# The bias of a recurrence: a one-row product on TensorE, or a scalar per partition in DVE's addition

## The diff under test

The product of the bias row with a row of ones, which opened each px bank, is gone, and the product with `w_state` opens the bank instead. The step's addition becomes one instruction with two additions, its scalar being the bias column of `cols0`. The bias row's tile and its load go too.

```diff
-        b_state = sb("b_state", 1, D)
...
-                             (rows0, "rows0"), (b_state[:], "b_state"), (w_op[:], "w_op"), (w_router[:], "w_router"),
+                             (rows0, "rows0"), (w_op[:], "w_op"), (w_router[:], "w_router"),
...
-        N_EARLY, N_MOE, N_LATE = 8 * 16, 2 * 16, 13 * 16
+        N_EARLY, N_MOE, N_LATE = 7 * 16, 2 * 16, 13 * 16
...
-                pe.matmul(PX[c % 2][:], b_state[:], ones[:].unsqueeze(1).broadcast_to([1, B, P]), start=True,
-                          stop=False, skip_group_check=True)
                 pe.matmul(PX[c % 2][:], w_state[:], xnT[:, c].rearrange("p b t -> p (b t)"),
-                          start=False, stop=True, skip_group_check=True).then_inc(px_ready, 1)
+                          start=True, stop=True, skip_group_check=True).then_inc(px_ready, 1)
...
-                nc.vector.tensor_tensor(now, now, prev, ALU.add).then_inc(chain_sum, 1)
+                nc.vector.scalar_tensor_tensor(out=now, in0=now, scalar=cols0[:, 0:1], in1=prev, op0=ALU.add,
+                                               op1=ALU.add).then_inc(chain_sum, 1)
```

More of the change, by code:

```diff
@@ L1807 @@
                            a["L0_ffn_ln2_b"]], 1),
-        "b_state": a["L0_attn_b_state"][None, :],
         "rows0": rows(a["L0_ffn_in_proj_b"], a["L0_ffn_out_proj_b"], a["L0_attn_b_gate"]),
```

## What the kernel has to compute

```python
px = jnp.einsum('btc,dc->btd', x, W_state) + b_state
g = jax.nn.sigmoid(jnp.einsum('btc,dc->btd', x, W_gate) + b_gate)

def step(state, inp):
    p_t, g_t = inp
    state = jnp.tanh(p_t + state)
    return (state, g_t * state)
...
xn = _layernorm(x, axis=-1)
s = _L0_attn_ref(xn, ...)            # the recurrence above
g = _silu(_L0_ffn_ref(xn, ...))      # attention within each token's group, top 2 of 8 experts
x = x + s * g
xn = _layernorm(x, axis=-1)
s = _L1_attn_ref(xn, ...)            # 16 heads of 64
g = _silu(_L1_ffn_ref(xn, ...))
x = x + s * g
```

## Baseline

| what | value |
|---|---|
| time, median of 3 (lowest, highest) | 475.57 us (470.7, 475.94) |
| the profiled execution: its own time / its span | 476.2 us / 474.4 us |
| PE busy | 399.2 us (84%) |
| DVE busy | 288.3 us (61%) |
| ACT busy | 224.3 us (47%) |
| POOL busy | 159.6 us (34%) |
| tanh of the steps (L1200), one | 178 ns, 512 times, 91.2 us in all |
| idle of DVE before the steps' addition (L1742) | 83.0 us, of it 79.3 us until the tanh |
| idle of ACT before the steps' tanh | 132.7 us, of it 128.3 us until the addition |
| mean granted TensorE clock | 0.948 |

### One profiled run, no edit

The page is one execution under the profiler, slowest core; times in us unless marked ns, Lnnn a source line. Parts: engine busy times, 40 slices in busy tenths (PEclk is TensorE's granted clock), DMA queues, the critical chain, the costliest instruction groups (busy, mean ns, idle before and its releaser), DMA issues.

```text
span 474.4 us, 13523 instructions
## 1 busy us (share of the span) xinstructions
PE 399.2 (84%) x5364; PEld 299.1 (63%) x5364; DVE 288.3 (61%) x1125; ACT 224.3 (47%) x908; POOL 159.6 (34%) x201
## 2 busy tenths in 40 slices
PE   3666299997896999999787799999899889969975
PEld 1225267664575676677656668687788756768865
DVE  2685758777546655568767777665757225717271
ACT  1333464547443655456447437474633532622512
POOL 4197713162401844034401404360324400320650
PEclk9956789999897999999899999999999999999989
DMA  7910000000000000000025537153443630371611
GB/s 207 396 49 1 2 0 0 2 1 1 0 3 0 0 2 2 0 1 1 3 46 134 140 47 164 15 128 55 102 82 91 96 86 0 93 113 39 139 41 35
DMA packets 44051, 27.46 MB, mean 58 GB/s; under 512 B 35411, under 2 KB 40532, under 8 KB 43476
## 3 DMA queue, kind: packets, MB, share of 16 engines
q1 hardware_dynamic: 43988, 26.60, 24.2%
HBM read 17.16 MB, written 9.44 MB: 56 GB/s over the span
## 4 chain that ended last, share of the span: by engine, by line
PE 45%; DVE 20%; issue 18%; ACT 9%; POOL 5%; DMA 2%; SPq 0%; DVEq 0%; ACTq 0%; POOLq 0%
PE bank L706 9%; PE bank L716 8%; PE bank L809 5%; DVE bank L1742 4%; PE bank L900 4%; PE bank L889 3%; ACT state L1200 3%; PE bank L829 3%; PE bank L644 2%; DVE x L1552 2%; POOL sums_words L575 2%; PE bank L650 2%; DVE x L1286 2%; PE bank L858 2%; PE bank L870 2%
## 5 line engine op out<-in xcount | busy, mean ns | idle before, releaser
L1200 ACT ACTIVATE state<-bank 128x4 f32<-128x4 f32 x512 | 91.2, 178 | 132.7 <-DVE bank L1742 128.3
L1742 DVE TENSOR_TENSOR bank<-bank,state 128x4 f32<-128x4 f32 x511 | 84.5, 165 | 83.0 <-ACT state L1200 79.3
L575 POOL TENSOR_TENSOR sums_words<-sums_words,own_token 128x512 f32<-128x512 f32 x32 | 32.4, 1044 | 152.6 <-DVE sums_words L1609 152.6
L706 PE MATMUL bank<-hnT,w 128*128 128x512 f32 x128 | 67.3, 640 | 7.4 <-ACT hg_words L1102 7.3
L716 PEld LDWEIGHTS bank<-w,hg_words 128*128 128x128 f32 x512 | 62.7, 193 | 15.5 <-issue 14.9
L809 PE MATMUL bank<-xn2T,w_qkv 128*64 128x128 f32 x1024 | 60.6, 278 | 7.5 <-ACT heads_words L1114 3.8
L809 PEld LDWEIGHTS bank<-xn2T,w_qkv 128*64 128x64 f32 x1024 | 57.0, 139 | 14.2 <-DVE xn_tok L1619 7.8
L716 PE MATMUL bank<-w,hg_words 128*128 128x128 f32 x512 | 63.0, 276 | 0.4 <-ACT hg_words L1102 0.4
L1102 ACT ACTIVATE hg_words<-bank 128x256 f32<-128x256 f32 x128 | 48.0, 382 | 22.7 <-PE bank L706 22.4
L1114 ACT ACTIVATE heads_words<-bank,bqk 128x128 f32<-128x128 f32 x128 | 40.1, 367 | 18.5 <-PE bank L809 18.5
L456 POOL TENSOR_TENSOR rstd<-var,exps 128x4 f32<-128x4 f32 x12 | 12.3, 1021 | 92.6 <-DVE var L1233 92.6
(11 more groups left out here) (145 smaller groups left out, 566.0 us busy)
## 6 DMA issues: line engine op xcount, KB each, us to landing
v_by_token<-xn_tok SPq DMA_DIRECT2D x16, 512.0 KB, 4.9
w<-v_by_token SPq DMA_DIRECT2D x64, 128.0 KB, 3.8
w<-in_w SPq DMA_DIRECT2D x2, 1024.0 KB, 9.0
w_qkv<-in_w_qkv SPq DMA_DIRECT2D x1, 1536.0 KB
ew<-in_experts SPq DMA_DIRECT2D x4, 257.5 KB, 3.9
x_tok<-in_x SPq DMA_DIRECT2D x4, 256.0 KB, 3.1
w_out<-in_w_out SPq DMA_DIRECT2D x1, 1024.0 KB
out_x<-hnT SPq DMA_DIRECT2D x8, 128.0 KB, 2.7
```

Source lines behind the costliest of these rows:

```text
L575: nc.gpsimd.tensor_tensor(pex[:, j, r].rearrange("p n (a g t) -> p (n a g) t", a=2, t=TB), sc1[:, j, r].rearrange("p n g -> p (n g)").unsq ...
L706: pe.matmul(bank[1 + n % 2][:], w1[:, (e * F + f * P):(e * F + (f + 1) * P)], h2T[:, c].rearrange("p b t -> p (b t)"), start=True, stop=Tr ...
L1200: nc.scalar.activation(state[:, t // P, :, t % P], PX[t // P % 2][:].rearrange("p (b t) -> p b t", b=B)[:, :, t % P], ACT.Tanh).then_inc(c ...
L1742: nc.vector.tensor_tensor(now, now, prev, ALU.add).then_inc(chain_sum, 1)
```

## On the chip

Slower: a run takes 2.1% more time than it did.

The changed kernel took 484.71 us (median of 4 runs, 483.79 to 486.1) and the kernel before, in the same comparison, 475.75 us (median of 4, 470.7 to 476.06). The ratio is 1.021 with a 95% interval of 1.0167 to 1.0253: slower by 2.1%, which is 10.0 us by the ratio (0.021 x 475.75) and 9.0 us by the medians. That the kernel became slower is clear; whether by more than 2% is not, as the interval lies on both sides of 1.02. The profiled execution took 484.54 us, its span is 482.8 us.

What follows compares the result with a forecast made beforehand. The prediction took the chain to be mostly TensorE's products, the recurrence not bounding the kernel alone. Plus 7, plus 3.5, minus 3 gave about plus 7.5 us on 474.4 us: 483 us, range 474 to 496 us.

Steps and rivals of the forecast that it cites:

- slower by over 2%: Whole kernel: one of three outcomes given chances, put at 39%, beside 55% within 2% and 6% faster by over 2%.
- The price of one addition, 165 ns to about 225 ns: Recurrence on DVE: a scalar per partition adds about 60 ns whatever the length, 30.7 us of DVE time over 512 steps.
- The rival, that the fetch hides in four elements or in the wait for the tanh: Recurrence's addition: scalar's fetch hidden, only the removed products count, time about 472 us; no chance of its own given.
- in the expert stage the longer addition is absorbed: Expert stage: TensorE sets the pace there, so DVE's longer step is absorbed; no separate size given.
- Its 7 us: Chain as it stood: about 120 of the 512 additions lie on it, and their longer time gives plus 7 us.
- 3.5 us for steps that would come onto it: First 60 us and after 230 us, little DVE and ScalarE slack: more steps join the chain, another 3 to 4 us.
- The removed products were put at minus 3 us: Four one-row products go: 2.07 us ahead of the recurrence and 1.05 us later leave the chain, others in part hidden.

## Review

### Why the prediction was right, and where a step of it was not

The main cause of the measured outcome: the bias, as a scalar per partition, makes each of the 512 additions of the recurrence 60 ns longer, and part of that is paid at the end. The scalar is one value per partition in SBUF; its price is called the fetch here. With that fetch put into the old kernel, the one-row product kept, the kernel took 487.71 us, 2.9% or 13.7 us more than the kernel before, which is the whole loss of 10 us and more. With the same instruction but a constant in it, the addition took 166 ns and the kernel 472.95 us, so neither the second operation nor a constant operand costs anything. The prediction had this cause and the direction. Its range of 474 to 496 us was wide, and would also have held the time of the kernel before; it gave the most weight, 55%, to a change within 2%, and 2.1% (1.7 to 2.5%) does not decide between that and slower by over 2%.

**The price of one addition, 165 ns to about 225 ns, was right.** It was taken from two pairs of evictions from a bank, one of each pair with a scalar per partition (343 against 285 ns, 614 against 547 ns), on the reading that the difference does not depend on the length. The addition of four elements measured 225 ns, 30.7 us over all steps. The Trainium skill, page "VectorE: DVE Perf Modes", section on the TRN2 errata, gives (N+151)/0.96 ns for an fp32 addition of two tensors, and calls it exact at 512 and 2048 elements; for four elements that is an estimate of 161 ns, and the trace, with 165 ns, agrees within 4 ns.

**The rival, that the fetch hides in four elements or in the wait for the tanh, fell.** From one addition to the next, with nothing in between, the loop went from 0.41 to 0.47 us.

**The step that failed: in the expert stage the longer addition is absorbed.** With the fetch only in the 259 steps beside the experts of the first layer, the kernel lost 4.6 us (2.9 to 6.4) of 15.5 us. The prediction took the stage as one, with TensorE as its limit. It has three stretches. In two of them, 60 to 108 us and 157 to 221 us, TensorE is busy 98 and 99% of the time, and 0.4 of 4.1 us and 1.5 of 5.9 us came through. Between 108 and 157 us it is busy 79%, the products wait for ScalarE's results (2.74 us before one of them), and over the stretch the products fell 3.4 us further behind, where the fetches are 3.9 us. Of these 3.4 us 1.45 us stand where TensorE runs without a gap and its granted clock differed: the same work took 7.86 us at 0.62 against 6.41 us at 0.77 before the change. So the loop accounts for some 2 us.

The prediction's own sum did not keep to that step either. Its 7 us priced every addition on the chain of waits, and that chain has additions in the expert stage too. The chain of the kernel before between 59.4 and 221 us, shares by line:

```profile
by line: PE bank L706 25.8%; PE bank L716 23.5%; PE bank L644 6.1%; DVE x L1552 5.3%; DVE bank L1742 4.4%; PE bank L660 4.2%; issue 2.9%; PE bank L650 2.8%; PE bank L641 2.6%; ACT hg_words L1102 2.4%; ACT state L1200 2.0%; DVE early_words L
```

4.4% of 161.6 us are 7.1 us, some 43 additions at 165 ns, or 2.6 us of fetches.

The two traces of the change itself hid the loss, with only 0.6 us more delay at the end of the expert stage than at its start; with the fetch in all steps and the products kept it was 2.2 us, with the fetch in this stage alone 5.3 us. Of the 3.1 us between the last two, 2.9 us are in one place. The same work of TensorE, without a gap, took 7.86 us at a granted clock of 0.62 with the fetch in this stage alone, and 4.98 us at 1.00 with the fetch in all steps. In the changed kernel one of the removed products, 1.05 us on the chain, is gone from the stage besides.

**The terms of the sum.** The fetch was put at 7 us on the chain as it stood and 3.5 us for steps that would come onto it, 10.5 us in all; it measured 13.7 us (10.2 to 17.2). Shares by stage, each measured with the fetch in these steps alone: 3.3 of 5.2 us in the first 86 steps, 4.6 of 15.5 us beside the experts, 5.1 of 10.0 us beside the second layer's attention units. The front was the least hidden: with the fetch in the first 86 steps alone the first expert product was 5.1 us late. The removed products were put at minus 3 us; removed alone, they gave minus 1.1 us (minus 3.0 to plus 0.8). The recurrence did start 2 us earlier, but 0.6 us of that were left at the first expert product, and its last addition was only 1.0 us earlier. Both terms were too favourable by the middle values, the fetch by some 3 us too small and the products by some 2 us too large. So the forecast, plus 7.5 us and 483 us, lies below the measured plus 10.0 us (7.9 to 12.0) and 484.71 us. The two parts measured alone add up to plus 12.6 us, more than the change made of both; their intervals are wide enough to cover the difference, so how much the removed products, and with them the load of the bias row, give back beside the fetch stays open between 1 and 4 us.

### What to carry to other kernels

A fixed price that is small beside a long instruction is large in a loop of short ones: a scalar per partition cost some 60 ns, here 36% of an addition of four elements, 512 times, to save four products of 1 to 2 us. Price it from a pair of instructions in the same trace that differ by that operand, and ask where it is paid by stretches and not by stages: an engine that is busy 59% of a stretch can still be on the loop that paces it, if another waits for its answer at each step. Before a microsecond or two between two traces is put down to the change, compare the granted clock of the same work in both. A bias that each step would have to fetch belongs in the work that is done once for many steps, as the one-row product did.

### What the runs showed of the hardware

- The same 38 matmuls without a gap took 4.98 us at a granted clock of 1.00 (2.4 GHz), 6.41 us at 0.77 and 7.86 us at 0.62, and the low stretches lay at other places from one kernel's trace to the next.
- The second operation of a DVE instruction and its constant were free at this size: 166 ns with `scalar=0.0`, 165 ns for the plain addition, 225 ns with the scalar in SBUF.
- ScalarE seems to pay for a scalar per partition too, and more. Groups by form of the changed kernel, all of 512 elements from a bank:

```profile
L1135 ACT COPY sums_words<-bank 128x512 f32<-128x512 f32 x32 | 18.4, 584 | 19.8 <-PE bank L867 19.8
...
L1126 ACT COPY z_tok<-bank 128x512 f32<-128x512 f32 x32 | 17.5, 594 | 1.1 <-PE bank L886 1.1
...
L1149 ACT ACTIVATE heads_words<-bank,ew 128x512 f32<-128x512 f32 x8 | 5.5, 687 | 10.5 <-PE bank L923 10.1
```

  The one with a bias per partition takes 93 ns more than one plain copy and 103 ns more than the other (function and operand differ together). The Trainium skill, page "ScalarE: Activation LUTs", section "What ACT_TABLE_LOAD costs", says that each operand of this kind adds about 93 ns; these rows are near it, with 93 and 103 ns. Moved into the tanh, the bias would then be likely to cost more per step than on DVE; no run here tried it.
